# Long cross attention: the three stacked copies of the queries made by SBUF to SBUF transfers in place of products and evictions

### Which function is being tuned?

```python
def _L1_xattn_ref(q, k, v, Wq, bq, Wk, bk, Wv, bv, Wo, bo):
    qh = _split_heads(q @ Wq.T + bq)          # q = layernorm(x), (32, 64, 128)
    kh = _split_heads(k @ Wk.T + bk)          # k = v = ctx_1024, (32, 1601, 128)
    vh = _split_heads(v @ Wv.T + bv)
    scores = jnp.einsum('bhqd,bhkd->bhqk', qh, kh) * scale
    attn = jax.nn.softmax(scores, axis=-1)
    out = jnp.einsum('bhqk,bhkd->bhqd', attn, vh)
    return out.transpose(0, 2, 1, 3).reshape(B, S, D_MODEL) @ Wo.T + bo
```

### What does the change do?

The repeated weight and bias, the 16 products (4 chunks of 4 blocks) and their 16 evictions are taken out. In their place SyncE issues, for each chunk, 12 transfers (3 parts of 4 blocks) of 32 partitions by 512 float32, 64 KB each, from `q_all` to `q_copies`. They stand in SyncE's order behind all the key transfers of batch 0 and ahead of its loop over batches. GpSimd waits for the first 12 before `spread_q` of batch 0, and for the other 36 before its loop over batches.

```diff
-        w_q3 = sb("w_q3", [P, BLOCKS, MAX_ROW])
-        bq3 = sb("bq3", [MAX_ROW, BLOCKS])
...
-        loads = [(ident, dr["ident"]), (w_q, dr["w_q4"]), (head_mask, dr["head_mask"]), (w_q3, dr["w_q4_copies"]),
-                 (bq3, dr["bq4_copies"])]
+        loads = [(ident, dr["ident"]), (w_q, dr["w_q4"]), (head_mask, dr["head_mask"])]
...
         @block.sync
+            def copy_queries(i):
+                at = slice(i * TC * P, (i + 1) * TC * P)
+                sp.wait_ge(q_ready, i + 1)
+                for part in range(PARTS):
+                    for blk in range(BLOCKS):
+                        sp.dma_start(q_copies[part * 32:(part + 1) * 32, blk, at], q_all[blk * 32:(blk + 1) * 32, at]).then_inc(q_copied if i else q_first_copied, 16)
...
             for half in range(2):
                 spread_keys(0, 0, half, True)
+            for i in range(CH):
+                copy_queries(i)
...
         @block.gpsimd
-            pool.wait_ge(q3_ready, BLOCKS)
+            pool.wait_ge(q_first_copied, 16 * PARTS * BLOCKS)
             spread_q(0, 0)
...
             pool.wait_ge(q_ready, CH)
-            pool.wait_ge(q3_ready, CH * BLOCKS)
+            pool.wait_ge(q_copied, (CH - 1) * 16 * PARTS * BLOCKS)
...
         @block.scalar
-                    act.wait_ge(q3_in_psum, (i - 1) * BLOCKS)
+                    act.wait_ge(q_in_psum, i - 1)
...
                 nc.scalar.activation(q_all[:, at], ps_b[:, 0], ACT.Identity, scale=SCALE, bias=bq_scaled[:]).then_inc(q_ready, 1)
-                for blk in range(BLOCKS):
-                    act.wait_ge(q3_in_psum, i * BLOCKS + blk + 1)
-                    nc.scalar.activation(q_copies[:, blk, at], ps_b[0:MAX_ROW, 1 + blk % 2], ACT.Identity, scale=SCALE,
-                                         bias=bq3_scaled[:, blk:blk + 1]).then_inc(q3_ready, 1)
...
         @block.tensor
-            def query_copies(i, blk):
-                if i or blk > 1:
-                    pe.wait_ge(q3_ready, i * BLOCKS + blk - 1)
-                nc.tensor.matmul(ps_b[0:MAX_ROW, 1 + blk % 2], w_q3[:, blk], hT[i % 2], start=True, stop=True).then_inc(q3_in_psum, 1)
...
             queries(0)
-            pe.wait_ge(o_bias_ready, 1)
-            for blk in range(BLOCKS):
-                query_copies(0, blk)
...
                 if i < CH - 1 and part == 4:
                     queries(i + 1)
-                if i < CH - 1 and part > 4 and part < 5 + BLOCKS:
-                    query_copies(i + 1, part - 5)
...
-            pe.wait_ge(q3_ready, CH * BLOCKS)
+            pe.wait_ge(o_bias_ready, 1)
```

More of the change, by code:

```diff
@@ L1671, in cross_attention_phase @@
         bq_scaled = sb("bq_scaled", [P, 1])
-        bq3_scaled = sb("bq3_scaled", [MAX_ROW, BLOCKS])
         k_block = [k_block0, sb("k_block1", [KR, BLOCKS, KEYS], F32R)]
@@ L1715, in cross_attention_phase @@
         q_ready = sem("q_ready")
-        q3_in_psum = sem("q3_in_psum")
-        q3_ready = sem("q3_ready")
+        q_first_copied = sem("q_first_copied")
+        q_copied = sem("q_copied")
         x_res_ready = sem("x_res_ready")
         first_loads = [(w_kv, dr["w_kv4"]), (cols, dr["cols"])]
-        loads = [(ident, dr["ident"]), (w_q, dr["w_q4"]), (head_mask, dr["head_mask"]), (w_q3, dr["w_q4_copies"]),
-                 (bq3, dr["bq4_copies"])]
+        loads = [(ident, dr["ident"]), (w_q, dr["w_q4"]), (head_mask, dr["head_mask"])]
         late_loads = [(w_ot, dr["w_o4"]), (brow, dr["rows"][:, ROWS.index("L1_xattn_bo")]), (w_o, dr["w_o4_pad"])]
@@ L2035, in _ @@
             nc.scalar.activation(bq_scaled[:], col("L1_xattn_bq"), ACT.Copy, scale=SCALE).then_inc(bq_ready, 1)
-            nc.scalar.activation(bq3_scaled[:], bq3[:], ACT.Copy, scale=SCALE).then_inc(bq_ready, 1)
-            act.wait_ge(bq_ready, 2)
+            act.wait_ge(bq_ready, 1)
             act.wait_ge(zeroed, 3)
@@ L2479, in layout @@
     a["w_q4"] = np.ascontiguousarray(f["L1_xattn_Wq"].T)
-    wq = a["w_q4"].reshape(128, 4, 32)
-    a["w_q4_copies"] = np.ascontiguousarray(np.concatenate([wq, wq, wq], 2))
-    a["bq4_copies"] = np.ascontiguousarray(np.tile(f["L1_xattn_bq"].reshape(4, 32).T, (3, 1)))
     a["block_mask"] = np.ascontiguousarray(np.tile(np.repeat(np.eye(4, dtype=np.float32), 8, 0), (4, 1)))
```

### Where does the old version spend its time?

One profiled execution on the slowest core, in us unless ns is written; L12 is line 12 of the kernel. 1 busy time (PEld: TensorE's weight loads), 2 busy tenths in 40 slices (PEclk: granted clock), 3 DMA queues, 4 the chain that ended last, 5 costly groups with the idle time before them and its releaser, 6 DMA issues.

```text
span 1667.7 us, 47402 instructions
## 1 busy us (share of the span) xinstructions
PE 1564.3 (94%) x16995; PEld 1255.3 (75%) x17010; DVE 1131.3 (68%) x2700; ACT 966.8 (58%) x1894; POOL 598.7 (36%) x611
## 2 busy tenths in 40 slices
PE   7989678998899999999999999999999898899998
PEld 5655565776488888888888888888887676676676
DVE  5666475565677877778777777877774776786444
ACT  4545354333577777777767777776776233454432
POOL 3431463114444343534434343342531433442000
PEclk9989898998899999999999999999999899998999
DMA  2120112004354545445454544545443101012000
GB/s 47 33 74 1 45 39 92 20 24 110 78 128 126 128 127 132 116 122 132 122 126 126 129 121 122 132 122 131 117 110 73 29 21 47 17 31 98 19 20 18
DMA packets 101457, 137.82 MB, mean 83 GB/s; under 512 B 26808, under 2 KB 71097, under 8 KB 100854
## 3 DMA queue, kind: packets, MB, share of 16 engines
q1 hardware_dynamic: 100356, 136.10, 31.6%
q10 hardware_dynamic: 1010, 0.48, 0.1%
HBM read 46.97 MB, written 10.49 MB: 34 GB/s over the span
## 4 chain that ended last, share of the span: by engine, by line
PE 87%; DVE 7%; ACT 2%; issue 1%; DMA 1%; SPq 1%; POOL 0%; POOLq 0%; DVEq 0%; ACTq 0%
PE xattn_ps_b L2243 13%; PE xattn_ring L2220 12%; PE xattn_ps_o L2258 12%; PE xattn_ring L2208 5%; PE xattn_ring L2204 5%; PE ffn1m_y_ps L1114 4%; PE ffn0m_y_ps L1114 4%; PE ffn1m_hid_ps L1104 3%; PE ffn0m_hid_ps L1104 3%; PE xattn_ring L2270 2%; DVE attn_nmax L575 1%; PE ffn1a_ps L724 1%; PE xattn_ps L724 1%; PE attn_ps L724 1%; PE ssm_pj L1481 1%
## 5 line engine op out<-in xcount | busy, mean ns | idle before, releaser
L2099 DVE TENSOR_REDUCE xattn_part_max<-xattn_ring 128x1 f32<-128x400 f32 (+1 forms) x1024 | 518.2, 567 | 171.3 <-PE xattn_ring L2220 163.3
L2009 ACT ACTIVATE xattn_expo<-xattn_ps_b 128x512 f32<-128x512 f32 (+1 forms) x832 | 442.8, 603 | 105.7 <-PE xattn_ps_b L2243 102.3
L2243 PE MATMUL xattn_ps_b<-xattn_q_block,xattn_k_block 104*128 104x256 f32 (+1 forms) x1664 | 343.6, 301 | 2.3 <-DVE xattn_q_block L2111 1.5
L2220 PE MATMUL xattn_ring<-xattn_k_hi,xattn_q_bd_r 128*128 128x400 f32 (+1 forms) x1024 | 320.9, 374 | 3.1 <-DVE xattn_part_max L2099 3.1
L2243 PEld LDWEIGHTS xattn_ps_b<-xattn_q_block,xattn_k_block 104*128 104x128 f32 (+1 forms) x1664 | 280.2, 186 | 42.2 <-issue 18.3
L1919 POOL TENSOR_TENSOR xattn_k_lo<-xattn_k_full,xattn_k_hi 128x400 fp32r<-128x400 f32 (+1 forms) x128 | 133.5, 1043 | 494.3 <-ACT xattn_k_full L1981 489.5
L2258 PE MATMUL xattn_ps_o<-xattn_expo,xattn_v 128*32 128x128 f32 x6656 | 208.3, 274 | 0.0
L2258 PEld LDWEIGHTS xattn_ps_o<-xattn_expo,xattn_v 128*32 128x32 f32 x6656 | 173.9, 110 | 26.5 <-issue 21.8
L2220 PEld LDWEIGHTS xattn_ring<-xattn_k_hi,xattn_q_bd_r 128*128 128x128 f32 x1024 | 171.1, 190 | 24.5 <-issue 15.4
L2208 PE MATMUL xattn_ring<-xattn_w_kv,xattn_c 128*128 128x128 f32 (+1 forms) x832 | 114.4, 276 | 0.0
L2208 PEld LDWEIGHTS xattn_ring<-xattn_w_kv,xattn_c 128*128 128x128 f32 (+1 forms) x832 | 105.3, 188 | 10.7 <-issue 0.9
(11 more groups left out here) (435 smaller groups left out, 2561.2 us busy)
## 6 DMA issues: line engine op xcount, KB each, us to landing
xattn_k_block<-xattn_k_hi SPq DMA_DIRECT2D x256, 100.1 KB, 2.2
xattn_k_block<-xattn_k_hi SPq DMA_DIRECT2D x256, 100.0 KB, 2.2
xattn_c<-ctxT SPq DMA_DIRECT2D x31, 800.5 KB, 4.0
xattn_k_block<-xattn_k_lo SPq DMA_DIRECT2D x128, 100.1 KB, 2.2
xattn_k_block<-xattn_k_lo SPq DMA_DIRECT2D x128, 100.0 KB, 2.2
ffn0m_w<-moe_w SPq DMA_DIRECT2D x2, 1024.0 KB, 7.1
ffn1m_w<-moe_w SPq DMA_DIRECT2D x2, 1024.0 KB, 7.8
xattn_x<-x SPq DMA_DIRECT2D x16, 64.0 KB, 2.1
```

The costliest lines, as they stand in the source:

```text
L2009: nc.scalar.activation(expo[n % EXPOS][0:kn, half * 512:half * 512 + 512], ps_b[0:kn, h % SCORES], ACT.Exp).then_inc(exp_ready, 1)
L2099: nc.vector.tensor_reduce(part_max[:, j, c:c + 1], src[:, 0:CK[c][1]], AX.X, ALU.max).then_inc(first_max, 1)
L2220: nc.tensor.matmul(dst[:, 0:w], q_bd_r[par][:, j * Q:(j + 1) * Q], k_hi[:, a:a + w], start=True, stop=True).then_inc(first_in_psum, 1)
L2243: m = nc.tensor.matmul(ps_b[0:kn, h % SCORES, blk % 2 * BC:(blk % 2 + 1) * BC], k_block[par][:, blk, k0:k0 + kn], q_block[par][:, blk * BC ...
```

### How fast was the old version?

| | before |
|---|---|
| time, median of 3 (lowest to highest) | 1671.7 us (1666.22 to 1672.33) |
| profiled execution, its own time | 1669.47 us |
| its span | 1667.7 us |
| mean granted TensorE clock | 0.972 of full |
| TensorE busy (matmul) | 1564.3 us, 94% |
| VectorE busy | 1131.3 us, 68% |
| ScalarE busy | 966.8 us, 58% |
| GpSimd busy | 598.7 us, 36% |
| chain that ended last, TensorE's share | 87% |
| VectorE `row_max` (L2099), mean of one | 567 ns |
| products for `q_copies` (L2301), x32 instructions | 415.8 to 446.7 us of the span |
| GB/s of the transfers, mean | 83 |

### What was expected?

The prediction took the chain of waits at 400 to 480 us, before TensorE fills, as the bound: some 5 us gained at batch 0, given back through SyncE's queue by batch 1, sum -2 to +3 us; 1673 us, range 1664 to 1683.

### Faster or slower?

About level: a run takes 0.33% more time than it did.

| | before | after |
|---|---|---|
| time, median (lowest to highest), 14 runs each | 1669.72 us (1666.22 to 1674.55) | 1674.97 us (1673.91 to 1678.73) |
| ratio to before, 95% interval | | 1.0033 (1.0022 to 1.0045) |
| span of the profiled execution | 1667.7 us | 1672.1 us |
| mean granted TensorE clock | 0.972 | 0.969 |
| matmul busy | 1564.3 us | 1551.1 us |

The account below looks back on a forecast made before the run.

Parts of the forecast that it names:

- prediction of no change: Whole kernel: 1673 us; chance 0.79 within 0.5%, 0.07 faster by over 0.5%, 0.14 slower.
- The gain in front: Batch 0's second pass, start of long attention: at about 446 us in place of 450.57, some 5 us earlier.
- it would be given back: Batch 1's second pass: at about 482 us in place of 478.93, losing the 5 us gain within one batch.
- the top of the sum: Upper end of the net effect, -2 to +3 us, with batch 1's second pass at about 482 us.
- Its lower end: The -2 us end of the net effect: at 0.51 us an issue, batch 1's second pass at 477 to 478.
- The place of the block: GpSimd's batch 1 low keys wait for copies landing at 462.6 us; the second ends at 469.9, not 461.2.
- The way to a large loss: SyncE's queue at 1.36 us an issue: copies last 65 us, batch 1 some 39 us later, 1711 us; slower 0.14.

### Why the prediction of no change came out as a small loss

The kernel became slower by about 5 us (ratio 1.0033, 1.0022 to 1.0045), and the main cause is the time that the 48 copies hold SyncE's queue: 31.6 us, in the stretch in which the queue should begin to send the keys of batch 1. When the same bytes went out in 24 issues (36 copies of 64 KB made 12 of 192 KB) with nothing else moved, the queue was busy for 16.0 us and the kernel took 1668.82 us, 0.9998 of before: the loss was gone. With the last 12 copies put behind batch 1's keys, and GpSimd's wait for them moved accordingly, it took 1668.40 us, 0.9984.

**The gain in front was forecast rightly.** The prediction said that without the 16 products the maxima of batch 0 could be spread near 440 us, and that its second pass would start at about 446 us, some 5 us earlier, held by copies that stand behind the keys in SyncE's queue. The maxima were spread at 437.34 in place of 449.10, the second pass started at 445.44 in place of 450.57, and GpSimd had waited 19.63 us for the first copies.

**That it would be given back was forecast rightly too, but its size was not.** The prediction put batch 1's second pass at 482 us, 3 us late; it came at 484.82, 5.9 us late, and with that the whole loss is there: from this point on the two kernels take 1188.8 and 1187.3 us to the end. The term that was mis-sized is the queue. The copies were priced at 0.61 us, the price of four issues in a row; 48 took 0.658 us each, so that the last landed at 463.8 and GpSimd began batch 1's low keys at 464.61 in place of 462.6, 2 us later. The last four of batch 1's key transfers took 3.33 us in place of the 2.4 put down for them, 0.9 us more. So the top of the sum, 3 us, was 2 to 3 us short, and 14 runs each tell the loss from no change. Its lower end took all copies at 0.51 us each; the shortest of them took 0.523 us and the median 0.590. That the forecast of 1673 us lies within 2 us of the measured 1674.97 is in part luck: it started from 1671.7 us, the median of three runs of before, and 14 runs gave 1669.72. As a difference, about 1 us was forecast and 5.3 were measured.

**The place of the block was told too narrowly.** The prediction said that only when the last copies have landed may GpSimd make batch 1's low keys, as if that wait were what counts. With that wait alone moved behind GpSimd's work for batch 2 the kernel took 1677.94 us, 1.0041, so the loss stayed: batch 1's keys could not go out before the 48 copies were issued in any case, TensorE waited 8.16 us for them in one piece, its granted clock in that stretch was 0.57, and batch 1 then took 28.96 us in place of 26.33. The wait and the queue stand one behind the other; taking one away leaves the other.

**What was not the cause.** TensorE waits 8.14 us ahead of batch 0 in the changed kernel. With the first 12 copies put between the two halves of batch 0's keys this wait fell to 2.84 us and batch 0 started 5.3 us earlier, yet the kernel took 1675.22 us (1.0037): batch 1 still started at 484.94 us. A gain ahead of a busy queue is swallowed by it. The way to a large loss that the prediction named, a queue that backs up to 1.36 us an issue, did not come.

**What the removed products were worth.** They brought the maxima of batch 0 forward by 11.8 us. In the best of the runs (the last 12 copies behind the keys, or 12 larger copies, with or without the first 12 earlier) batch 1 starts 1.9 to 3.7 us earlier than before and batch 2 0.5 to 1.2 us: batch 1 then waits 2.4 to 8.1 us for its keys, and takes 27.8 to 29.0 us in place of 26.35, the first products behind that wait at 0.77 us a pair in place of 0.48; the granted clock was 0.71 to 0.91 in the ten microseconds with the wait (470 to 480 us), where the kernel before has 1.00. The queue and GpSimd's order for batch 1 limit this beginning; TensorE's products were in front of that limit. The copies also postponed GpSimd's own work for batch 0, which began at 439.89 us in place of 421.87 and stands ahead of batch 1's low keys in its order. Which of the two holds batch 1 is seen in the traces. With the last 12 copies behind the keys the queue was idle from 460.50 us until GpSimd's second low keys ended at 463.44, and sent them at 463.53; with the 12 larger copies, first 12 earlier or not, it likewise sent them 0.1 us after they ended. There GpSimd holds it. With the last 12 copies behind the keys and the first 12 earlier, those low keys ended at 459.66, and the queue came to them at 465.98: there the queue holds it. No run changed the order of GpSimd's work, so what that would bring is open.

### What carries over to other kernels?

In this kernel transfers that replaced engine work cost the time that their issue held a queue, because the next batch's keys stood behind them in it. So look for the first transfer behind the new ones and the moment it is needed; here a gain made ahead of that point did not come through. Where copies must go through such a queue, few and large ones may do (36 into 12 took the loss away here), and so may putting those that are needed late behind those that are needed soon (12 of 48 moved, with GpSimd's wait for them, took it away too).

### What did the runs show of the hardware?

An issue cost SyncE's queue little more for three times the bytes. In the kernel with the larger copies the 12 of 64 KB held it for 7.6 us and the 12 of 192 KB for 8.4 us; with the first 12 put earlier it was 7.6 and 9.3 us. What grew was the time to landing: a median of 2.0 us and 3.0 at most for the 48 copies of 64 KB, 4.5 us and 6.9 at most for the 12 of 192 KB. The Trainium skill, page "DMA: Bandwidth & Descriptors", section "Rules for kernel authors", advises to coalesce many small transfers, since under 64 KB one mostly pays overhead; this case agrees that coalescing pays, here at 64 KB, and shows the price on the issuing queue.

A wait cost more than its length where the clock fell in it. In the kernel with only GpSimd's wait moved, 8.16 us without a product were followed by products at 0.77 us a pair; the granted clock was 0.57 in the ten microseconds that hold the wait and 0.91 in the next ten, so a part of this ran at the lower level of 1.2 GHz, and batch 1 took 28.96 us in place of 26.33. After 2.73 us in the changed kernel the same pair took 0.47 us, after 2.44 us in the kernel with the last copies behind the keys 0.77 us, so the length of the wait alone does not tell. The Trainium skill, page "TensorE: Matmul & The Clock Gate", section "What's actually happening", says that the throttled state is the default and that activity releases it; the trace agrees.

VectorE's normalisation of four tiles for the third chunk took 4.91 us in the kernel before, and 1.11 us after (timelines of the two, VectorE, the line of the third chunk):

```profile
422.25 4.91 DVE L2081 TENSOR_SCALAR xattn_expo<-xattn_x_res,xattn_mv,xattn_rstd 128x128 f32<-128x128 f32 x4
```

```profile
419.87 1.11 DVE L2081 TENSOR_SCALAR xattn_expo<-xattn_x_res,xattn_mv,xattn_rstd 128x128 f32<-128x128 f32 x4
```

Before, GpSimd worked on the queries of batch 0 in that stretch (from 421.87 to 427.08 us); after, this work came later, when the copies had landed. Two of the four instructions took 2.0 us each before, beside two GpSimd products of 1.89 us each and ending with them; after, none of the 16 took over 0.35 us. In the six kernels of the experiments, with that work later too, the four took 1.1 us. So 3.8 us of the 11.8 that the maxima came forward look like GpSimd's absence and not TensorE's products, but in no run were the products taken out and GpSimd's work left in its place. The Trainium skill, page "SBUF — State Buffer", section "SBUF: two separate sides", says that a port pair is locked for a whole instruction by GpSimd or by VectorE in a two-port mode, and that the other waits. The 2.0 us beside 1.89 us fit that, but no run here shows the port.
